# A block's first expert weights: loaded from DRAM into four buffers instead of copied from a resident table

### Which function is being tuned?

```python
def _L0_ffn_ref(input_features, centroids, ln_g, ln_b, w1, b1, w2, b2):
    E, D, F = (8, 128, 512)
    x = input_features.reshape(-1, D)
    aff = x @ centroids.T
    onehot = one_hot(argmax(aff, axis=1), E)
    xhat = (x - mean(x)) * rsqrt(var(x) + 1e-5)
    xn = xhat[None] * ln_g[:, None, :] + ln_b[:, None, :]
    h = relu(einsum('etd,efd->etf', xn, w1) + b1[:, None, :])
    y = x[None] + einsum('etf,edf->etd', h, w2) + b2[:, None, :]
    a = sigmoid(x @ centroids.T).T[:, :, None]
    gated = a * y + (1.0 - a) * x[None]
    return einsum('te,etd->td', onehot, gated)
```

### What was edited?

The table `w1` in SBUF goes, with the 8 loads that filled it during the main loop. Instead ScalarE's queue issues one transfer of 256 KB per block from the DRAM tensor `w1t`, at a register-given expert, into one of four buffers `w1b`; four are issued ahead of the first block, and block b+4's right behind ScalarE's relu of block b. TensorE waits for the transfer's semaphore before each `hidden`. The expert's number is carried four blocks ahead instead of two.

```diff
-        w1 = sb("w1", [P, E, F])
...
-        w1b = two("w1b", [P, F])
+        w1b = [sb(f"w1b{i}", [P, F]) for i in range(4)]
...
+        d_w1 = [sem(f"dma_block_weights{i}") for i in range(4)]
...
-        N_CONST, N_BIAS, N_LATE, N_WEIGHTS = 3, 10, 4, 2 * E
+        N_CONST, N_BIAS, N_LATE, N_WEIGHTS = 3, 10, 4, E
...
-                if 0 <= k < 2 * E:
-                    part = slice(k // 2, k // 2 + 1)
-                    if k % 2 == 0:
-                        sp.dma_start(w1[:, part, :], w1t[:, part, :]).then_inc(d_weights, 16)
-                    else:
-                        sp.dma_start(w2[:, part, :, :], w2t[:, part, :, :]).then_inc(d_weights, 16)
+                if 0 <= k < E:
+                    part = slice(k, k + 1)
+                    sp.dma_start(w2[:, part, :, :], w2t[:, part, :, :]).then_inc(d_weights, 16)
...
-                if b.c < 2:
-                    wait_b(pe, "act_w1", b.n)
+                wait_for(pe, d_w1[b.c % 4], 16 * (b.c // 4 + 1))
                 wait_b(pe, "act_xT", b.n)
                 for c in range(FC):
-                    last = mm(HT[u][c // 2][:, (c % 2) * P:(c % 2 + 1) * P], w1b[u][:, c * P:(c + 1) * P],
+                    last = mm(HT[u][c // 2][:, (c % 2) * P:(c % 2 + 1) * P], w1b[b.c % 4][:, c * P:(c + 1) * P],
...
-            def stage_w1(b, e):
-
-                u = b.c % 2
-                cp(w1b[u][:, :], w1[:, bass.ds(e, 1), :].rearrange("p e f -> p (e f)")
-                   ).then_inc(*ffn["act_w1"].done("act_w1"))
+            def load_w1(b, e):
+
+                nc.scalar.dma_start(w1b[b.c % 4][:, :], w1t[:, bass.ds(e, 1), :].rearrange("p e f -> p (e f)")
+                                    ).then_inc(d_w1[b.c % 4], 16)
...
-            def first_two(b):
+            def first_four(b):
 
                 ac.wait_ge(d_late, 16 * N_LATE)
                 ac.wait_ge(d_weights, 16 * N_WEIGHTS)
                 ac.wait_ge(s_tab, 1)
-                e0, e1 = expert(b), expert(b.on(1))
-                stage_w1(b, e0)
-                stage_w1(b.on(1), e1)
-                return e0, e1
+                e_ = [expert(b.on(k)) for k in range(4)]
+                for k in range(4):
+                    load_w1(b.on(k), e_[k])
+                return e_
...
-            def step(b, e0, last):
-
-                e2 = expert(b.on(2)) if b.c + 2 < last else None
+            def step(b, e0, e2, last):
+
+                e4 = expert(b.on(4)) if b.c + 4 < last else None
                 relu(b, e0)
+                if e4 is not None:
+                    load_w1(b.on(4), e4)
                 base(b)
                 if e2 is not None:
-                    stage_w1(b.on(2), e2)
                     turned(b.on(2), e2)
-                return e2
+                return e4
```

More of the change, by code:

```diff
@@ L391, in decoder_kernel @@
         ffn = {k: Steps(sem(f"ffn_{k}"), k, NBLK) for k in
-               ("pe_xT", "pe_h", "pe_y", "act_xT", "act_w1", "act_relu", "dve_xh", "dve_relu",
+               ("pe_xT", "pe_h", "pe_y", "act_xT", "act_relu", "dve_xh", "dve_relu",
                 "dve_yb", "dve_yo", "act_base")}
@@ L1217, in _ @@
             exp(g31, 1)
-            e0, e1 = first_two(Block(0))
+            es = first_four(Block(0))
             norm_x1(g30)
-            turned(Block(0), e0)
+            turned(Block(0), es[0])
             x1_turned(g30)
-            turned(Block(1), e1)
+            turned(Block(1), es[1])
             squares(g29)
@@ L1227, in _ @@
             for c in range(NBLK):
-                e0, e1 = e1, step(Block(c), e0, NBLK)
+                es = es[1:] + [step(Block(c), es[0], es[2] if c + 2 < NBLK else None, NBLK)]
                 if c == 2:
```

### What did one profiled run look like?

The page is one execution under the profiler, slowest core; times in us unless marked ns, Lnnn a source line. Parts: engine busy times, 40 slices in busy tenths (PEclk is TensorE's granted clock), DMA queues, the critical chain, the costliest instruction groups (busy, mean ns, idle before and its releaser), DMA issues.

```text
span 593.4 us, 24915 instructions
## 1 busy us (share of the span) xinstructions
PE 541.8 (91%) x7951; PEld 417.1 (70%) x7951; DVE 503.1 (85%) x1794; ACT 457.3 (77%) x1230; POOL 426.1 (72%) x820
## 2 busy tenths in 40 slices
PE   3799999999999999999999999998889999999994
PEld 2457666666666666666666666665688898899994
DVE  2887999989999999999899999989878777777773
ACT  2767767888777888777887777877679797899993
POOL 3333688888888888888888888877767756554553
PEclk9989999999999999999999999999989999999998
DMA  5521111112221212321122111110312222322210
GB/s 164 73 64 39 31 38 39 55 58 73 88 63 56 57 56 75 90 58 56 57 61 64 45 39 38 39 30 26 78 35 56 67 61 83 94 73 67 71 53 11
DMA packets 55182, 35.35 MB, mean 60 GB/s; under 512 B 14976, under 2 KB 50433, under 8 KB 55056
## 3 DMA queue, kind: packets, MB, share of 16 engines
q1 hardware_dynamic: 50160, 24.44, 15.7%
q0 software_dynamic: 4320, 8.66, 4.4%
q10 hardware_dynamic: 576, 0.66, 0.4%
HBM read 24.46 MB, written 9.74 MB: 58 GB/s over the span
## 4 chain that ended last, share of the span: by engine, by line
PE 68%; DVE 13%; issue 10%; ACT 3%; POOL 2%; SPq 1%; DVEq 1%; DMA 0%; POOLq 0%; ACTq 0%
PE side L945 9%; PE side L746 6%; PE quad L694 5%; PE quad L930 4%; PE side L807 4%; PE side L930 4%; PE side L665 4%; PE side L675 3%; PE quad L727 3%; PE side L843 3%; PE quad L732 3%; PE quad L686 3%; PE side L656 2%; DVE t__1 L1385 2%; DVE hT L1558 2%
## 5 line engine op out<-in xcount | busy, mean ns | idle before, releaser
L2023 POOL DMA_INDIRECT out<-yo,rb x71 | 70.4, 992 | 60.4 <-DVE yo L1765 54.8
L945 PE MATMUL side<-w,hT 128*128 x568 | 77.4, 280 | 5.2 <-DVE hT L1558 4.4
L1043 ACT ACTIVATE ex<-qk,cf 128x512 f32<-128x512 f32 x128 | 81.9, 713 | 0.0
L1405 DVE TENSOR_REDUCE mx<-quad 128x16 f32<-128x1024 f32 x64 | 75.1, 1214 | 7.2 <-PE quad L694 5.6
L1991 POOL DMA_INDIRECT expert_rows<-pay,sli x64 | 65.2, 1018 | 17.4 <-issue 16.6
L945 PEld LDWEIGHTS side<-w,hT 128*128 128x128 f32 x568 | 69.7, 193 | 8.0 <-issue 7.8
L1059 ACT ACTIVATE prob<-quad 128x1024 f32<-128x1024 f32 x64 | 62.0, 1021 | 9.2 <-PE quad L732 7.5
L746 PE MATMUL side<-prob,vau 128*32 128x64 f32 x2048 | 41.6, 222 | 13.8 <-issue 7.6
L746 PEld LDWEIGHTS side<-prob,vau 128*32 128x32 f32 x2048 | 32.4, 110 | 20.8 <-issue 16.1
L1548 DVE TENSOR_SCALAR xh<-rb 128x128 f32<-128x128 f32 x71 | 25.7, 363 | 24.9 <-issue 22.5
L1156 ACT COPY w1b<-w 128x512 f32 x71 | 43.5, 615 | 0.0
(11 more groups left out here) (270 smaller groups left out, 1630.3 us busy)
## 6 DMA issues: line engine op xcount, KB each, us to landing
rb<-expert_rows SPq DMA_DIRECT2D x71, 68.0 KB, 1.8
xin<-in_x SPq DMA_DIRECT2D x32, 128.0 KB, 2.4
cin<-in_ctx SPq DMA_DIRECT2D x32, 128.0 KB, 3.2
xr<-in_x SPq DMA_DIRECT2D x32, 128.0 KB, 2.2
w<-in_w1t SPq DMA_DIRECT2D x8, 256.0 KB, 3.6
w<-in_w2t SPq DMA_DIRECT2D x8, 256.0 KB, 3.5
out<-yo,rb POOLq DMA_INDIRECT x71
expert_rows<-pay,sli POOLq DMA_INDIRECT x64, 2.5
```

The lines of the kernel that those rows point to most:

```text
L945: last = mm(YB[u][:, 0:D], hT[u][:, c, :], w2[:, bass.ds(e, 1), c, :], start=c == 0, stop=c == FC - 1)
L1043: act(ex[g.par][:, i, :, :].rearrange("p a t -> p (a t)"), qk[g.par][:, :, :].rearrange("p a t -> p (a t)"), ACT.Copy, scale=own4[:, i:i + ...
L1405: v.tensor_reduce(mx[g.par][:, 2 * h_:2 * h_ + 2, :], quad[:, 2 * h_:2 * h_ + 2, :].rearrange("p r (h k) -> p r h k", k=SQ), AX.X, ALU.max ...
L2023: v.indirect_dma_start(out=o_rows, out_offset=bass.IndirectOffsetOnAxis(ap=number, axis=0), in_=yo[b.c % 4][:, :], in_offset=None, bounds_ ...
```

### How fast was the old version?

| | us |
|---|---|
| time, median of 3 runs (lowest, highest) | 593.18 (592.21, 593.97) |
| the profiled execution: its own time, its span | 595.24, 593.4 |
| TensorE matmul busy (share of span) | 541.8 (91%) |
| VectorE busy | 503.1 (85%) |
| ScalarE busy | 457.3 (77%) |
| GpSimd busy | 426.1 (72%) |
| mean granted TensorE clock (share of full speed) | 0.991 |
| bytes moved by DMA; mean rate over the span | 35.35 MB; 60 GB/s |

### Did it help?

About level: a run takes 0.47% more time than it did.

| | before | after |
|---|---|---|
| time, median (runs), us | 591.82 (24) | 594.59 (24) |
| lowest, highest | 590.47, 593.97 | 593.29, 596.26 |
| profiled execution: its own time, its span | 595.24, 593.4 | 594.32, 592.5 |
| ScalarE busy | 457.3 (77%) | 430.4 (73%) |
| HBM read | 24.46 MB | 40.97 MB |

The ratio is 1.0047, with a 95% interval of 1.0037 to 1.0057: slower by about 2.8 us. The profiled execution of before took longer than any of its 24 runs (595.24 us against a median of 591.82 and a highest of 593.97), so the two spans can't be subtracted; the traces are compared from a common event on.

A forecast was written before the change was run, and what follows sets the result against it. TensorE was taken to set the pace at 1.91 us per block. The terms, +1.2 us at the head, up to -1 in the mixed stretch and 0 in the full one, gave about +0.8 us: 594.0 us, range 591.2 to 599.0.

The forecast's parts named there:

- The full stretch: 510 to 580 us: TensorE paces at 1.91 us per block, ScalarE has about 0.17 us slack; gain 0.
- The issue per block: ScalarE, each block: issuing 256 KB takes 0.47 us and replaces a 0.61 us copy, cycle about 1.60 us.
- The rival: Blocks: a register-addressed transfer holds ScalarE about 0.9 us, cycle 2.03 us, about 8.5 us lost over 71 blocks, time 602.
- Weights in time behind the head: Later blocks: weights land 3.5 us after issue, four blocks ahead leaves 5.7 us, so TensorE should not wait.
- The head: First blocks: a load issued at 427.5 us lands near 431.0, 0.8 us late or a bit more; +1.2 us.
- The mixed stretch: Before 510 us, where main-loop leftovers hold up VectorE too: ScalarE's relief may give back 0 to 1 us.

The follow-up runs named there:

- block transfers alone: Changed kernel with the resident table back and blocks 0 to 3 copied from it by ScalarE, blocks 4 to 70 by transfers: 593.64 us, ratio 1.0029.
- The head alone: Kernel before with only the first four blocks' weights from DRAM, by four transfers on ScalarE's queue; blocks 4 to 70 still copied: 594.23 us, ratio 1.0045.

### Why was the prediction right or wrong?

**The main cause.** The change made the kernel slower by 2.8 us (ratio 1.0047) in the passage from attention to the blocks. There ScalarE's queue has to read four experts' numbers and issue four transfers, one after the other, right ahead of a norm that TensorE is waiting for. In the trace this norm starts 3.09 us behind the last exponentials, where it was 1.08 us; TensorE waits 2.2 us for it, where it waited 0.2. With the first four blocks' weights transferred that way and all later blocks still copied, the kernel took 594.23 us (ratio 1.0045). With the same four transfers issued by SyncE it took 591.77 us (0.9995). With the whole change but the first four transfers issued by SyncE it took 592.86 us (1.0005).

Those two cures also issued the transfers some 9 us earlier, and a late landing lay hidden under the late norm: the first block's weights landed 1.4 us after the moment at which TensorE, at its pace of before, would have wanted them. In the trace of the changed kernel the norm and the transposes behind it were the later path: the weights had landed 0.65 us before the matmuls could start. The queue's time is enough for the loss by itself: with the four reads and issues moved ahead of the exponentials block 0's weights landed 3.7 us before TensorE came to them, and the kernel still took 594.27 us (1.0040). What would be left if the queue's time were free and the transfers were issued no earlier was not run; by the trace it would be up to 1.4 us.

**The full stretch: right.** The prediction gave TensorE 1.91 us per block and ScalarE some slack, so that taking a copy off ScalarE would be worth nothing. After the change ScalarE's busy time in 70 us fell from 67.42 to 53.72 us and TensorE stayed full, 69.94 of 70. A share of 96% looked like a second bottleneck and was none: seen where ScalarE had fallen behind, its cycle was 1.74 us.

**The issue per block: right in kind, a bit high in size.** The prediction took 0.47 us from another queue's load of the same size; it was 0.34 us. The rival, an issue of 0.9 us that would make ScalarE the bottleneck and cost 8.5 us, did not happen.

**Weights in time behind the head: right.** The prediction held that four blocks of lead are enough. No idle time stands ahead of the matmuls that read the weights. The traffic did no harm that shows either: with 59 transfers of 256 KB added to the kernel before, the DMA share rose to 0.75 and the time stayed (ratio 0.9996, 0.9980 to 1.0012).

**The head: the step that failed.** The prediction gave it +1.2 us, for weights that would land too late for the first block. It expected them 0.8 us late or a bit more; at the old pace they would have been 1.4 us late. But this was not the path that ended last. The prediction priced the transfers by their landing and left out the time that the issuing queue itself spends in order: four reads at about 0.6 us and four issues at about 0.5 us from start to start, about 4.5 us in all. It even allowed for an issue under the exponentials; the first 1.4 us of the reads did go there, the issues didn't. And it didn't ask what stands behind them in ScalarE's program. The first matmuls of the hidden layer need not only weights: TensorE's program has the transposes of `xn`, the norm's result, ahead of them, and these need ScalarE. The measured size in the trace is +2.0 us at the second block's transpose, against the +1.2 forecast; the +3.4 at the third holds a stretch of lower clock too, which came later in the kernel before. The Trainium skill, page "DMA: Bandwidth & Descriptors", section "Anatomy of one DMA — SWDGE (gpsimd) path", puts the sequencer's share of a transfer at about 50 ns, for a transfer issued by GpSimd. No run here shows that share. For the queue that ScalarE uses the trace has 0.34 us for the issue instruction alone, and the account goes by that.

**The mixed stretch: no gain.** The prediction let ScalarE's relief give back up to 1 us before 510 us. From block 7 to block 41 the traces show 0.7 us lost, but the kernel with unused transfers added shows 0.65 us there as well, and its time did not move; so a loss isn't shown. A gain isn't either: with the head's transfers on SyncE the kernel stands at 1.0005 (0.9993 to 1.0018), which leaves room for 0.4 us and not for 1.

**The total.** The forecast was 594.0 us with a range of 591.2 to 599.0, and 594.59 us was measured, 0.6 above it. That closeness is luck: two errors met. The forecast sat on a first median of 593.18 us (3 runs) for the kernel before, 1.4 us more than its median over 24 runs, 591.82; and the change itself was put at +0.8 us, where +2.8 was measured. "Within 0.3%" was held the likeliest (0.43) and slower came out (0.37), by 0.47%.

**What stays open.** With the block transfers alone the kernel took 593.64 us (1.0029, 1.0013 to 1.0045), and the two parts' costs add up to more than the whole change costs. Some of it is that kernel's own: its extra reads in the first blocks show as 0.5 us at block 3. The rest (0.9 us between blocks 28 and 41 in its trace) was not separated. The head alone costs 2.6 us by its median time and 1.07 us in its one trace, counted from the first block's transpose to the last block's. Part of such differences is the place of the stretch at TensorE's lower clock: the trace of before has one at 436.1 to 439.5 us and the trace of the changed kernel one at 428.7 to 432.1, while the traces of two others (the transfers moved ahead of the exponentials, and the whole change with its head on SyncE) have none in the blocks before 584 us and stand 1.0 us ahead of before at the last block. Over the untraced runs only the mean granted clock is known: 17 of 58 runs of before had 0.996 or more, and none of the 38 runs of the changed kernel and of the one with its head alone. What this is worth in time was not measured.

### What carries over to other kernels?

Price a transfer twice: by when it lands, and by what its issue, with the register reads ahead of it, takes from the queue that issues it. Where a burst of issues stands at a change of stages, look at the next instruction of that queue and at who waits for it; moving the burst within the same queue only helps if the idle time there is as long as the burst, and a queue with nothing urgent behind it (here SyncE's) took it at no cost that shows (ratio 0.9995). Behind the wait that ends last look for the next one: here late weights lay hidden under the late norm, with 0.65 us to spare. Don't price a difference of half a microsecond between two single traces. An engine busy 96% of a stretch is not its bottleneck as long as its cycle, read where it has fallen behind, is shorter than the pace.

### What did the runs show of the hardware?

- A register-addressed transfer of 256 KB in ScalarE's queue takes 0.34 us for its issue instruction and about 0.5 us from start to start; a read of a number from SBUF into a register takes 0.28 us for the load and 0.17 us for the two instructions behind it, about 0.6 us from start to start. The reads ran while an activation was still running: the first began 1.4 us before the exponentials ended. A transfer of 256 KB, the first of four in a row on ScalarE's queue, had landed 3.0 us behind its issue (428.65 - 425.62).
- 219 GB/s of transfers (DMA share 0.75) beside a full TensorE cost no time that shows (ratio 0.9996); the fetch of rows landed in 3.0 us and not in 1.8.
- TensorE's granted clock fell to 0.50 (1.2 GHz) for 3.4 us at the start of the blocks in six of the eight traces, and a change moved the place: at 428.7 us in the changed kernel, right behind a pause of 2.19 us, and at 436.1 us in the kernel before, 1.8 us behind the end of a pause of 1.59 us. A pause does not bring it each time: with the first four transfers on SyncE's queue TensorE paused for 1.59 us too, until 432.20, and the clock stayed at its upper level up to 584 us. What decides it is not shown. It shifts milestones: +3.4 us at block 2 were +1.4 at block 4.
